# An encoder-decoder layer and a second attention on 8 cores: both attentions run tile by tile in one unbroken row of sixteen slots

## The diff under test

Both attentions become one row of sixteen slots, each one head group and one query tile (four units): self tile 0, self tile 1, cross tile 0, cross tile 1, four slots each. A tile's output product, residual, norm and cross queries are worked on in the slots of the other tile. TensorE takes all products between the slots' own work from one generator of steps, so many to each gap as a table says. The values of both attentions have buffers of their own. Contexts and scales are made per slot, 128 columns wide, and the cross queries per tile, 128 columns wide. The second and third norm are computed per tile, with the inverse root as a power on GpSimd in place of ScalarE's Sqrt (four table loads in place of seven); scale and bias of these norms move from VectorE to ScalarE. GpSimd rounds cross_k, cross_q, last_k, cross_out and last_v chunk by chunk with the cuts of the contexts between; ScalarE rounds cross_v and w1_0, and VectorE takes two chunks of w1_0's rest. The cross values come ahead of the cross keys, the mask is loaded per tile, the first two last values are steps of the row. MLP and last layer keep their code.

```diff
+ORDER = [("self_k", 0, 6), ("self_k", 1, 7), ("self_k", 2, 0), ("self_k", 3, 1),
+         ("self_q", 0, 2), ("self_q", 1, 3), ("self_q", 2, 4), ("self_q", 3, 5),
+         ("self_v", 0, 6), ("self_v", 1, 7), ("self_v", 2, 6), ("self_v", 3, 7),
+         ("cross_v", 0, 6), ("cross_v", 1, 7), ("cross_v", 2, 6), ("cross_v", 3, 7),
+         ("self_out", 0, 6), ("cross_k", 0, 7), ("cross_k", 1, 6), ("self_out", 1, 7), ("cross_k", 2, 6),
+         ("cross_k", 3, 7), ("last_k", 0, 6), ("cross_out", 0, 7), ("last_k", 1, 6), ("last_k", 2, 7), ("last_k", 3, 6),
+         ("last_v", 0, 2), ("last_v", 1, 3), ("cross_out", 1, 7), ("last_v", 2, 2), ("last_v", 3, 3)]
+ORDER += [("hidden", m, 6 + m % 2) for m in range(M)]
+ORDER += [("last_q", g, 6 + g % 2) for g in range(G)] + [("last_ctx", c, 6 + c % 2) for c in range(C)]
+ORDER += [("last_out", n, 6 + n % 2) for n in range(len(OUT_PARTS))]
...
+SLOTS = 2 * QT * G
+UNITS = GH * SLOTS
...
+NORMS = [(1, 0), (1, 1), (2, 0), (2, 1)]
+NORM_SLOT = {6: 0, 10: 1, 14: 2}
...
+GAPS = {0: (0, 0, 0, 0, 10, 14), 5: (1, 1, 2, 2, 4, 6), 6: (0, 0, 0, 0, 0, 12), 7: (2, 2, 4, 4, 3, 5),
+        10: (1, 1, 2, 2, 3, 6), 11: (3, 3, 4, 4, 4, 6)}
+USUAL_GAPS = (1, 1, 2, 2, 3, 5)
...
+            def power_of(n):
+                pool.wait_ge(stat, STAT_OF[n])
+                pool.tensor_tensor(rstd[:, 0:1], std[:, 0:1], power[:], ALU.pow).then_inc(std_done, 1)
...
+            def cut_contexts(s):
+                which, t, g = slot(s)
+                pool.wait_ge(ctx_done, s + 1)
+                pool.tensor_copy(queries[:, g, HI, tokens(t)], scaled[:, s % 2]).then_inc(ctx_hi, 1)
+                pool.wait_ge(ctx_hi, s + 1)
+                pool.tensor_tensor(queries[:, g, LO, tokens(t)], scaled[:, s % 2],
+                                   queries[:, g, HI, tokens(t)].bitcast(F32), ALU.subtract).then_inc(ctx_lo, 1)
...
+            rests("self_k")
+            rests("self_v")
+            rests("enc")
+            rests("cross_v")
+            rests("self_out")
+            add_bias(0, 0)
+            both("cross_k", 0)
+            cut_contexts(0)
+            both("cross_k", 1)
...
+            rests("w1_0")
+            power_of(3)
+            add_bias(2, 1)
...
+            def round_second_queries(t, half):
+                act.wait_ge(q_made, 2 * t + half + 1)
+                for g in (2 * half, 2 * half + 1):
+                    act.activation(queries[:, g, HI, tokens(t)], query_bank(half)[:, g % 2 * P:(g % 2 + 1) * P],
+                                   ACT.Identity, bias=column("cross_q", g)).then_inc(q_hi, 1)
...
+            def scale_rows(n):
+                l, t = NORMS[n]
+                act.wait_ge(x_turned, C + n + 1)
+                if n:
+                    act.wait_ge(x_cut, C + n)
+                for c in range(C):
+                    act.activation(full2[:, c], rows_bank(n)[:, c * P:(c + 1) * P], ACT.Identity,
+                                   bias=column(f"ln{l + 1}_b", c), scale=column(f"ln{l + 1}_s", c)).then_inc(x_full, 1)
+                act.wait_ge(x_full, C * (n + 2))
+                act.activation(xT2[:, HI, :, tokens(t)], full2[:], ACT.Copy).then_inc(x_hi, 1)
...
+            for s in range(SLOTS):
+                u = s * GH
+                if s:
+                    take(u - 2)
+                    take(u - 1)
+                    take_scales(s - 1)
+                if s in NORM_SLOT:
+                    scale_rows(NORM_SLOT[s])
+                exponent(u)
+                after_first(s)
+                exponent(u + 1)
+                take(u)
+                after_second(s)
+                exponent(u + 2)
+                after_third(s)
+                exponent(u + 3)
+                take(u + 1)
+            take(UNITS - 2)
+            take(UNITS - 1)
+            take_scales(SLOTS - 1)
+            round_keys("last_k", 3)
+            round_values(0)
+            act.wait_ge(ctx_done, SLOTS)
+            act.wait_ge(ctx_lo, SLOTS - 1)
+            act.activation(queries[:, G - 1, HI, tokens(QT - 1)], scaled[:, (SLOTS - 1) % 2], ACT.Copy).then_inc(ctx_hi, 1)
...
+            round_block("w1_0")
+            round_values(1)
+            scale_rows(3)
...
+            def moments(n):
+                l, t = NORMS[n]
+                dve.wait_ge(ready, ready_upto(NUMBER["self_out" if l == 1 else "cross_out", t]))
+                dve.bn_stats(stats[:, 0, :], xr[:, t]).then_inc(stat, 1)
+                dve.wait_ge(stat, STAT_OF[n] - 2)
+                dve.bn_aggr(mv[:, 0, :], stats[:, 0, :]).then_inc(stat, 1)
+                dve.wait_ge(stat, STAT_OF[n] - 1)
+                dve.tensor_scalar(std[:, 0:1], mv[:, 0, 1:2], EPS, None, ALU.add).then_inc(stat, 1)
+            def normalise(n):
+                l, t = NORMS[n]
+                dve.wait_ge(std_done, n + 2)
+                if n:
+                    dve.wait_ge(x_turned, C + n)
+                dve.tensor_scalar(xh2[:], xr[:, t], mv[:, 0, 0:1], rstd[:, 0:1], ALU.subtract, ALU.mult)\
+                    .then_inc(normed, 1)
+            def rest_of_rows(n):
+                l, t = NORMS[n]
+                dve.wait_ge(x_hi, C + n + 1)
+                dve.tensor_tensor(xT2[:, LO, :, tokens(t)], full2[:], xT2[:, HI, :, tokens(t)].bitcast(F32),
+                                  ALU.subtract).then_inc(x_cut, 1)
...
+            for s in range(SLOTS):
+                u = s * GH
+                apply_mask(u)
+                apply_mask(u + 1)
+                if s:
+                    invert(s - 1)
+                add_away(u)
+                apply_mask(u + 2)
+                add_away(u + 1)
+                if s:
+                    scale_contexts(s - 1)
+                in_the_middle(s)
+                apply_mask(u + 3)
+                add_away(u + 2)
+                add_away(u + 3)
+                at_the_end(s)
+            invert(SLOTS - 1)
+            rest_of_keys("last_k", 3)
+            scale_contexts(SLOTS - 1)
+            rest_of_values(0)
+            dve.wait_ge(ctx_hi, SLOTS)
+            dve.tensor_tensor(queries[:, G - 1, LO, tokens(QT - 1)], scaled[:, (SLOTS - 1) % 2],
+                              queries[:, G - 1, HI, tokens(QT - 1)].bitcast(F32), ALU.subtract).then_inc(ctx_lo, 1)
             rest_of_values(1)
-            scale_x(2, 0)
-            for c in range(C):
-                if c + 1 < C:
-                    scale_x(2, c + 1)
-                rest_of_x(2, c)
-                if c == 2:
-                    rest_of_values(2)
+            residual(CROSS, 1)
+            moments(3)
+            rest_of_chunk("w1_0", 2)
+            normalise(3)
+            rest_of_chunk("w1_0", 3)
+            rest_of_rows(3)
...
+            def second_queries(t, half):
+                blk = BLOCKS.index("cross_q")
+                if half:
+                    pe.wait_ge(ready, ready_upto(NUMBER["cross_k", 0 if t == 0 else 3]))
+                for g in (2 * half, 2 * half + 1):
+                    for i, (c, hl, r) in enumerate(PIECES):
+                        if g == 0 and i % len(PASSES) == 0:
+                            if t == 0:
+                                block_ready(blk, c)
+                        if g == 0 and i == 0:
+                            pe.wait_ge(x_hi, C + t + 1)
+                            pe.wait_ge(x_cut, C + t + 1)
+                        mm = pe.matmul(query_bank(half)[:, g % 2 * P:(g % 2 + 1) * P],
+                                       w[:, ring_slot(blk), hl, c, g * P:(g + 1) * P], xT2[:, r, c, tokens(t)],
+                                       start=(i == 0), stop=(i == len(PIECES) - 1))
+                        if i % 2 and (g % 2, i) != (1, len(PIECES) - 1):
+                            yield
+                mm.then_inc(q_made, 1)
+                yield
...
+            def filling():
+                yield from rows_by_features("self_v", 2, x1_tile)
+                yield from rows_by_features("self_v", 3, x1_tile)
+                for t in range(KT):
+                    yield from rows_by_features("cross_v", t, enc_tile)
+                yield from rows_by_features("self_out", 0, ctx_tile)
+                yield from project("cross_k", 0, enc, S)
+                yield from second_queries(0, 0)
+                yield from second_queries(0, 1)
+                yield from project("cross_k", 1, enc, S)
+                yield from rows_by_features("self_out", 1, ctx_tile)
+                yield from project("cross_k", 2, enc, S)
+                yield from project("cross_k", 3, enc, S)
+                yield from second_queries(1, 0)
+                yield from second_queries(1, 1)
+                yield from project("last_k", 0, enc, S)
+                yield from rows_by_features("cross_out", 0, ctx_tile)
+                for g in range(1, G):
+                    yield from project("last_k", g, enc, S)
+                for t in (0, 1):
+                    yield from rows_by_features("last_v", t, enc_tile)
...
```

(256 more changed lines are left out.)

641 lines of the change are left out of this document (259 added, 382 removed).

## What the kernel has to compute

```python
# per batch item, S = 512 rows, H = 512 features, 16 heads of 32
ln = layernorm(x, ln1_s, ln1_b)
q, k, v = split(ln @ w_qkv + b_qkv, 3)
x = x + attention(q, k, v, mask_self) @ w_ao + b_ao
q = layernorm(x, ln2_s, ln2_b) @ w_q + b_q
k, v = split(enc @ w_kv + b_kv, 2)
x = x + attention(q, k, v, mask_cross) @ w_co + b_co
x = x + gelu(layernorm(x, ln3_s, ln3_b) @ w1 + b1) @ w2 + b2
# second layer, one head of 512 features
q, k, v = x @ w_q2.T, enc @ w_k2.T, enc @ w_v2.T
x = x + alpha * (softmax(q @ k.T / sqrt(512)) @ v) @ w_o2.T

def attention(q, k, v, mask):            # per head
    s = (q @ k.T) / sqrt(32)
    s = s * mask - 10000 * (1 - mask)
    return softmax(s) @ v
```

## Baseline

| | us |
| --- | --- |
| time, median of 3 | 278.37 (277.89 to 279.56) |
| the profiled execution | 277.38, its span 275.6 |
| spans of the 8 cores | 273.5 to 275.6 |
| TensorE matmul busy | 238.2 (86%) |
| VectorE busy | 184.2 (67%) |
| ScalarE busy | 159.3 (58%) |
| GpSimd busy | 111.1 (40%) |
| chain that ended last | PE 67%, DVE 19%, issue 6%, ACT 4%, DMA 3% |

### One profiled run, no edit

One profiled execution on the slowest core, in us unless ns is written; L12 is line 12 of the kernel. 1 busy time (PEld: TensorE's weight loads), 2 busy tenths in 40 slices (PEclk: granted clock), 3 DMA queues, 4 the chain that ended last, 5 costly groups with the idle time before them and its releaser, 6 DMA issues.

```text
span 275.6 us, 4804 instructions; the slowest of 8 cores (273.5 to 275.6 us)
## 1 busy us (share of the span) xinstructions
PE 238.2 (86%) x1768; PEld 189.1 (69%) x1768; DVE 184.2 (67%) x393; ACT 159.3 (58%) x349; POOL 111.1 (40%) x152
## 2 busy tenths in 40 slices
PE   0099998679898879995889799989998999999995
PEld 0076986456566558893666557768887989979795
DVE  1779656987878814858796878725999749552422
ACT  2282762886959852634786869855563644472320
POOL 1099699961001093197403910290063523080000
PEclk9999999999999999999899999999999999999999
DMA  5964875405000014013320040004036474000002
GB/s 74 356 221 153 251 272 205 152 21 212 0 0 2 26 54 152 2 19 134 78 114 0 4 152 2 0 4 152 0 102 224 166 273 153 0 2 0 2 0 76
DMA packets 5206, 26.28 MB, mean 95 GB/s; under 512 B 704, under 2 KB 960, under 8 KB 2496
## 3 DMA queue, kind: packets, MB, share of 16 engines
q1 hardware_dynamic: 5184, 25.98, 28.3%
HBM read 25.46 MB, written 0.52 MB: 94 GB/s over the span
## 4 chain that ended last, share of the span: by engine, by line
PE 67%; DVE 19%; issue 6%; ACT 4%; DMA 3%; SPq 0%; DVEq 0%; ACTq 0%
PE ps L832 15%; PE ps L818 12%; PE ps L999 7%; PE ps L1010 7%; PE ps L884 6%; PE ps L910 5%; PE ps L873 5%; DVE ps L632 5%; DVE tile L643 4%; DMA xr<-in_x 3%; DVE w L689 2%; PE ps L1050 2%; PE ps L1062 2%; PE ps L1031 2%; DVE xT L584 2%
## 5 line engine op out<-in xcount | busy, mean ns | idle before, releaser
L290 POOL TENSOR_TENSOR w<-staged,w 128x256 fp32r<-128x256 f32 x100 | 79.2, 826 | 63.8 <-ACT w L395 51.6
L632 DVE SCALAR_TENSOR_TENSOR ps<-ps,mask 128x512 f32<-128x512 f32 x64 | 42.8, 692 | 15.1 <-PE ps L873 15.1
L441 ACT ACTIVATE tile<-tile,least 128x512 f32<-128x512 f32 x64 | 45.9, 720 | 11.3 <-DVE least L643 11.3
L454 ACT ACTIVATE pT<-ps 128x512 f32<-128x512 f32 x64 | 37.5, 595 | 17.9 <-PE ps L884 17.7
L643 DVE CUSTOM_DVE_ANT_0 tile<-ps,away 128x512 f32<-128x512 f32 x64 | 42.4, 682 | 0.0
L884 PE MATMUL ps<-ident,tile 128*128 128x128 f32 x256 | 38.4, 282 | 3.2 <-ACT pT L454 3.2
L884 PEld LDWEIGHTS ps<-ident,tile 128*128 128x128 f32 x256 | 29.6, 143 | 16.0 <-ACT tile L441 6.6
L395 ACT ACTIVATE w<-staged 128x512 fp32r<-128x512 f32 x52 | 28.4, 620 | 7.2 <-PE ps L832 3.2
L818 PE MATMUL ps<-enc,w 128*128 128x512 f32 x96 | 30.1, 421 | 2.8 <-DVE keys L592 1.5
L313 POOL CAST queries<-scaled 128x256 fp32r<-128x256 f32 x6 | 2.4, 397 | 67.4 <-DVE scaled L668 67.4
L689 DVE TENSOR_TENSOR w<-staged,w 128x512 fp32r<-128x512 f32 x30 | 24.3, 852 | 4.2 <-ACT w L395 4.1
(11 more groups left out here) (83 smaller groups left out, 334.2 us busy)
## 6 DMA issues: line engine op xcount, KB each, us to landing
staged<-in_weights SPq DMA_DIRECT2D x20, 1024.0 KB, 5.2
staged<-in_enc SPq DMA_DIRECT2D x1, 1024.0 KB, 6.4
bias_out<-in_rows SPq DMA_DIRECT2D x3, 256.0 KB, 6.3
xr<-in_x SPq DMA_DIRECT2D x2, 256.0 KB, 5.4
xh<-in_x SPq DMA_DIRECT2D x2, 256.0 KB, 7.5
bias_v<-in_rows SPq DMA_DIRECT2D x2, 256.0 KB, 10.9
mask<-in_mask_self SPq DMA_DIRECT2D x1, 512.0 KB, 7.3
mask<-in_mask_cross SPq DMA_DIRECT2D x1, 512.0 KB, 3.3
```

Source lines behind the costliest of these rows:

```text
L290: last = pool.tensor_tensor(block_part(n, LO)[:, c, first:first + PIECE], staged[:, n % STAGES, c, first:first + PIECE], block_part(n, HI) ...
L441: act.activation(tile[:, u % TILES], tile[:, u % TILES], ACT.Exp, scale=-1.0, bias=least[:, u % TILES:u % TILES + 1], accum_out=rowsum[:, ...
L454: act.activation(pT[:, head % P_HEADS, :, t * P:(t + 1) * P], turn_bank(u).rearrange("p (k q) -> p k q", k=KT), ACT.Copy).then_inc(taken, 1)
L632: dve.scalar_tensor_tensor(score_bank(u) if j < KEPT else tile[:, u % TILES], score_bank(u), -float(HD) ** -0.5, mask[:, t], ALU.mult, ALU ...
```

## Measured

New time over old: 1.049, so slower.

The changed kernel takes 292.19 us (291.86 to 292.8) beside 278.97 us for the kernel before on the same chip: ratio 1.049, 95% interval 1.045 to 1.053, so 13 us slower where 5 us faster were forecast. Its profiled execution has a span of 289.9 us on the slowest core. The kernel before was measured again beside the runs of the experiments, 277.59 us beside the first four and 278.10 beside the last two, and their ratios are to it; the changed kernel was not, so differences to it are uncertain by about 1 us.

The account below looks back on a forecast made before the run. TensorE was taken to set the time only in part from the first scores to the MLP. Of some 18 us idle, 8 go to added matmul time and 5 stay idle, leaving 5 us won: 273 us, range 265.5 to 281.

Parts of the forecast that it names:

- idle time used: From the first scores to the MLP, even spreading over sixteen slots uses 13 of some 18 us of TensorE idle time.
- added matmul time: In the attention slots, narrower contexts and cross queries add 8 us of TensorE work: 5 and 3.
- TensorE limits the stretch between the first scores and the MLP in part: From 43.6 to 197.9 us TensorE sets the time only in part; the two attention starts leave 10.2 us idle.
- A usual slot: One of sixteen attention slots, holding 14 product steps, scores, turns, contexts and scales: about 7.6 to 8 us of TensorE.
- Some 18 us idle can be used: From the first scores to the MLP, some 18 us of TensorE idle time is what the change can win.
- 5 to 7 us will be left: Over all slots 5 to 7 us idle remain, as VectorE comes level with TensorE in slots with residual and norm.
- Narrow cross queries cost 3 us: Cross queries as 96 matmuls of 128 columns: 14.4 us upper bound, 7.2 at half; 3 us put on them.
- Narrow contexts cost 5 us: Contexts as 512 half-width matmuls at 40 ns make 20.4 us, where 256 took 15.5: 5 more.
- The way to the slow side: VectorE's extra work and in-order waits hold every slot to about 9 us; kernel near 282 us; slower given 0.18.

## Looking back

### Why the prediction was wrong

The prediction said 273 us, 5 us faster: of 18 us in which TensorE idled, 8 would be paid for narrower matmuls and 5 left. The change made the kernel 13 us slower (278.97 to 292.19 us). The main cause is that TensorE, which does the same products, got some 17 us more busy time for them, while the idle time that the change was to use shrank by 3.5 us only. Two parts of the 17 us were shown by taking them alone: the cross queries, which cost about twice as much in 128-column halves (5.75 to 10.83 us), and the lower clock of TensorE behind its new waits (6.5 us). A third part, some 6 us, was measured but not explained. Both terms of the sum failed by about the same amount: idle time used, put at 13 us, was 3.5; added matmul time, put at 8, was 17.4. Idle and busy time are counted here from the first scores to the fifth hidden product of the MLP, behind which both kernels run alike.

1. *TensorE limits the stretch between the first scores and the MLP in part, and its idle time lies at the start of the attentions.* Right: of some 18 us idle, 10.2 lay there. A usual slot (one head group of one query tile, without a norm, queries or late keys beside it), put at 7.6 to 8 us of TensorE, measured 7.87 us.

2. *Some 18 us idle can be used, and 5 to 7 us will be left.* Here the sum failed first. Idle time was 19.7 us before and 16.1 us after. It moved: 2.9 us before the first turn (the transposes of the first tile), where the first slot has nothing for TensorE until the first exponent; 2.2 and 0.6 us in the slot where ScalarE scales the first norm's rows ahead of the exponents, while the queries, which need those rows, hold up all filling work behind them; 2.3 and 1.0 us before scores that need the cross keys made just ahead of them; 1.8 us behind a residual and a norm; 2.3 us at the head of the MLP; and some 3 us in smaller waits. With VectorE's statistics cut to an eighth TensorE's waits for VectorE's keys, masked scores and norm shrank by 1.6 us together.

3. *(Not in the prediction.) The waits cost twice.* Behind three of these waits (the first turn, the slot of the first norm, the head of the MLP) the granted clock was low: mean 0.86 over 11.9 us, 0.62 over 8.5 with 0.83 over the 10.7 that follow, and 0.77 over 7.5. One minus the clock times the stretch gives 1.7 + 3.2 + 1.8 + 1.7 = 8.4 us of full-speed time lost, an estimate, beside 1.7 us in the kernel before (0.91 over 18.6 us). With transposes that nobody reads put into these three waits, the changed kernel took 285.73 us, 6.5 us less, with nothing else changed. The Trainium skill ("TensorE: Matmul & The Clock Gate", What's actually happening) says that the clock depends on how busy TensorE has lately been and is 1.2 GHz after idling; by that rule the trace agrees: 24 query matmuls took 5.36 us after a wait of 2.19 us, and 2.87 us with that wait filled.

4. *Narrow cross queries cost 3 us.* Too low. In the kernel before, with the queries alone made in 128-column halves, the time rose by 6 us (284.19 us, ratio 1.0223). The 96 matmuls took 10.83 us where 48 of 256 columns took 5.75, so 5.1 us more: half the width saves nothing, since weight loading was busy throughout at both widths (10.68 of 10.70 us and 5.75 of 5.76) and the halves need twice the loads. In the changed kernel most of the first tile's 48 ran at the low clock besides. With two thirds of the query matmuls left out of the changed kernel it took 286.59 us, 5.6 us less.

5. *Narrow contexts cost 5 us.* Wrong the other way: in the kernel before, with the contexts alone made narrow, the time did not change (277.87 us, ratio 0.9994), 512 records taking 15.6 us and 256 wide ones 15.5. The price was taken from records of another shape of work, the scales, at 40 ns a record; the narrow contexts took 30.

6. The balance of the changed kernel from the traces: busy time +20.1 us, of which 2.7 are a value product that moved into the stretch, 5.1 are the queries' width, 6.7 the clock (8.4 less 1.7, the estimate above); idle time -3.5 us. What remains of the busy time, 5.6 us, no run isolated. The kernel with the three waits filled shows the same rest: without the unread transposes TensorE is busy 158.5 us there, 13.8 more than before at the same mean clock, and 2.7 and 5.1 of these leave 6.0. The usual slots hold most of it: two of them took 15.73 us with 28 product steps in them, the same work before 12.68 to 12.89 us of TensorE with 18; at 0.228 us a step that leaves 9.35 and 8.6 to 8.8, by estimate 4 to 6 us over sixteen slots. The trace gives a candidate: a product cut into pieces between turns costs TensorE about 0.1 to 0.2 us a piece over its 0.23 us a step (one step alone 0.32 us, three 0.78, five 1.33), and a usual slot has six pieces where two slots before had six. With filled waits and a third of the queries together the kernel took 282.38 us, still 4.8 us over the one before, part of it by new waits and a new fall of the clock. That the rest is the pieces is argued, not shown; the contexts in halves of their own are an estimated 1.2 us of it.

The way to the slow side that the prediction named, slots held at 9 us by VectorE and by in-order waits, was near in kind: the sixteen slots averaged 9.3 us. But seven of them ran at 7.8 to 8.0 us, full of TensorE's work, and the two longest, of 13.4 and 11.9 us, ran in part at the low clock. It put the kernel at 282 us, 10 below what was measured.

### What to carry to other kernels

Before splitting a product so that its parts can start earlier, price the parts at their own width on the engine: where weight loading is busy throughout and so paces the stream, halving the columns of each matmul doubles the loads and nearly doubled the cost of the product here (5.75 to 10.83 us). Idle time is not gained by moving work about until each new wait has other work that is ready in the same in-order queue (16.1 of 19.7 us stayed here), and a wait of 2 to 3 us on TensorE can halve the clock of the work behind it: look at the granted clock of the stretches behind every new wait, and try unread transposes in the wait to see what it costs.

### What the runs showed of the hardware that was not expected

- 128-column products of 128-row, 4-byte weights take nearly as long as 256-column ones (113 and 120 ns each), with weight loading busy all the time in both. With 32-column weights, narrowing did cut the time of a record in half (512 records in 15.6 us, 256 in 15.5).
- Similar waits did not have the same effect: the clock fell behind one of 2.19 us (slot 6), and stayed at 1.00 behind one of 2.33 us (before slot 10). Only the granted clock of the stretch tells.
- The inverse root of 128 numbers as a power on GpSimd took 0.56 us between VectorE's work in a slot, and 0.93 us at the head of the MLP, where it stands in the chain that ended last.
